# Second attention: normalised rows made by ScalarE instead of VectorE

## What was changed

In the second attention GpSimd computes two more small columns for each pair behind rstd: the product mean * rstd, and its negative, the offset. ScalarE then makes the two rows of the next pair as row * rstd + offset, by two activations (Identity with a scale and a bias for each partition), in its list behind the copy of the weighted values `oT` 1 and in front of the first exponentials of the slot. VectorE no longer makes rows in the slots. The first pair's rows are still made by VectorE, which waits for the offset first. The first attention and the norm ahead of the feed-forward layer are as before.

```diff
@@ -327,8 +327,11 @@
 class Norm:
 
 
-    def __init__(self, name, c, H, sb, sem):
-        self.c, self.H = c, H
+    def __init__(self, name, c, H, sb, sem, shifted=False):
+        self.c, self.H, self.shifted = c, H, shifted
+        if shifted:
+            self.product, self.shift = (sb(name + x, [P, 2], F32) for x in ("product", "shift"))
+            self.product_done, self.shift_done = sem(name + "product_done"), sem(name + "shift_done")
         self.stats = sb(name + "stats", [P, 2, 6], F32)
         self.mv = sb(name + "mv", [P, 2, 2], F32)
         self.vareps = sb(name + "vareps", [P, 2], F32)
@@ -355,6 +358,19 @@
         pool.wait_ge(self.vareps_done, q.val(1, 1))
         pool.tensor_tensor(self.rstd[0:S, :], self.vareps[0:S, :], self.c["neghalf"][0:S, :],
                            ALU.pow).then_inc(self.rstd_done, 1)
+        if self.shifted:
+            pool.wait_ge(self.rstd_done, q.val(1, 1))
+            pool.tensor_tensor(self.product[0:S, :], self.mv[0:S, :, 0], self.rstd[0:S, :], ALU.mult).then_inc(
+                self.product_done, 1)
+            pool.wait_ge(self.product_done, q.val(1, 1))
+            pool.tensor_tensor(self.shift[0:S, :], self.product[0:S, :], self.c["minus1"][0:S, :], ALU.mult).then_inc(
+                self.shift_done, 1)
+
+    def scaled_rows(self, act, q, dst, ready):
+        act.wait_ge(self.shift_done, q.val(1, 1))
+        for s in range(2):
+            act.activation(dst(s), rows_of(self.H, q, s), ACT.Identity, bias=self.shift[0:S, s:s + 1],
+                           scale=self.rstd[0:S, s:s + 1]).then_inc(ready, 1)
 
     def rows(self, dve, q, dst, ready):
         dve.wait_ge(self.rstd_done, q.val(1, 1))
@@ -380,7 +396,7 @@
     SCALE = float(HD) ** -0.5
     NBANK = 4
 
-    norm = Norm(name, c, H, sb, sem)
+    norm = Norm(name, c, H, sb, sem, shifted=not twin)
     xn = sb(name + "xn", [P, 2, D], F32)
 
     HALF = BF16 if twin else F16
@@ -708,6 +724,10 @@
                 act.wait_ge(turned, q.val(DUOS, d + 1))
                 act.activation(pT[d % 2][0:S], psT[0:S, :, 0:S], ACT.Copy).then_inc(pT_done, 1)
 
+            def rows(p):
+                if not (p.last or ended(p)):
+                    norm.scaled_rows(act, p.shift(1), lambda s: xn[0:S, s, :], xn_done)
+
             def exps(p, d):
                 if ended(p):
                     return
@@ -756,6 +776,7 @@
                 copy_out(p, "v", 1)
                 copy_out(p, "v", 2)
                 copy_out(p, "oT", 1)
+                rows(p)
                 exps(p, 0)
                 pT_copy(p, 2, back=True)
                 copy_out(p, "v", 3)
@@ -927,6 +948,8 @@
             if twin:
                 dve.tensor_reduce(second[:], ident[:].rearrange("p (g t d) -> p g t d", t=2, d=HD)[:, :, 1, :], AX.XY,
                                   ALU.add).then_inc(second_done, 1)
+            if norm.shifted:
+                dve.wait_ge(norm.shift_done, 1)
             norm.rows(dve, Pair(0), lambda s: xn[0:S, s, :], xn_done)
             for _, use in banks.front:
                 low_half(None, *use)
@@ -968,7 +991,6 @@
                 largest(p, 0)
                 aggregate(p)
                 low_half(p, "oT", 1)
-                rows(p)
                 mask_scores(p, 1)
                 inverse(p, 0)
                 largest(p, 1)
```

## What the kernel has to compute

```python
def _layernorm(x, axis=-1, eps=1e-05):
    m = jnp.mean(x, axis=axis, keepdims=True)
    v = jnp.var(x, axis=axis, keepdims=True)
    return (x - m) / jnp.sqrt(v + eps)
...
    h = h + _L1_attn_ref(_layernorm(h, axis=-1), L1_attn_w_q, L1_attn_w_k, L1_attn_w_v, L1_attn_w_o)
...
    a = jnp.einsum('nhtd,nhsd->nhts', q, k) / math.sqrt(q.shape[3])
    a = jnp.where(causal_forbidden[None, None], -jnp.inf, a)
    a = jax.nn.softmax(a, axis=3)
    y = jnp.einsum('nhts,nhsd->nthd', a, v).reshape(a.shape[0], t, -1)
    return y @ w_o
```

## Baseline

| | before |
|---|---|
| time, median of 2 runs | 1463.26 us (1462.56 to 1463.96) |
| profiled execution | 1465.73 us, its span 1464.0 us |
| TensorE matmuls busy | 1352.1 us (92%) |
| VectorE busy | 1070.1 us (73%) |
| ScalarE busy | 981.4 us (67%) |
| GpSimd busy | 476.7 us (33%) |

### One profiled run, no edit

How to read it: one execution, slowest core, us unless ns; L and a number is a source line. 1 busy time by engine, 2 the same in 40 slices (tenths; PEclk the granted TensorE clock), 3 DMA queues, 4 the chain that set the end, 5 groups by cost and what they waited for, 6 DMA issues and landing times. The chain is left out here.

```text
span 1464.0 us, 40313 instructions
## 1 busy us (share of the span) xinstructions
PE 1352.1 (92%) x14362; PEld 1165.3 (80%) x14362; DVE 1070.1 (73%) x2357; ACT 981.4 (67%) x3470; POOL 476.7 (33%) x534
## 2 busy tenths in 40 slices
PE   7599999999489999999998999999999999985878
PEld 5488888887389999999997788888888888874755
DVE  2488888887477777777774577777777777765975
ACT  2299999999247554445445577777777777773964
POOL 4055555444312121212120123222232322234945
PEclk9799999999699999999999899999999999998965
DMA  9111111000200000000000000000000000000012
GB/s 235 42 40 38 37 37 35 31 16 14 78 9 16 7 14 8 14 7 14 7 7 1 1 2 1 0 0 0 0 0 0 0 0 0 0 2 1 0 33 70
DMA packets 17853, 29.93 MB, mean 20 GB/s; under 512 B 3816, under 2 KB 8648, under 8 KB 17672
## 3 DMA queue, kind: packets, MB, share of 16 engines
q1 hardware_dynamic: 16264, 26.72, 6.2%
q0 software_dynamic: 1536, 2.53, 0.6%
HBM read 24.27 MB, written 3.74 MB: 19 GB/s over the span
## 5 line engine op out<-in xcount | busy, mean ns | idle before, releaser
L1216 ACT ACTIVATE f_silu<-f_psD 128x228 f32<-128x228 f32 x256 | 92.3, 361 | 176.1 <-PE f_psD L277 174.8
L720 ACT ACTIVATE a_E<-a_E,a_rmax 114x114 f32<-114x114 f32 x512 | 191.9, 382 | 22.9 <-DVE a_rmax L836 22.9
L1346 DVE TENSOR_TENSOR f_hid<-f_silu,f_psW 128x228 f32<-128x228 f32 x256 | 99.5, 389 | 85.1 <-ACT f_silu L1216 68.1
L793 POOL TENSOR_TENSOR a_E<-a_E,a_rinv 114x912 f32<-114x912 f32 x64 | 111.3, 1739 | 145.0 <-DVE a_rinv L857 145.0
L877 DVE TENSOR_TENSOR a_qkT_low<-a_psM,a_qkT_high 128x456 f16<-128x456 f32 (+1 forms) x192 | 119.4, 622 | 40.7 <-ACT a_qkT_high L683 28.5
L793 POOL TENSOR_TENSOR f_x<-f_x,a_rinv 114x912 f32<-114x912 f32 x64 | 108.8, 1710 | 118.4 <-DVE a_rinv L857 118.4
L275 PE MATMUL a_psM<-a_xT_high,a_late_high 128*128 128x228 f16 x512 | 136.5, 267 | 10.4 <-DVE a_qkT_low L877 8.4
L683 ACT ACTIVATE a_qkT_high<-a_psM 128x456 f16<-128x456 f32 (+1 forms) x160 | 87.3, 546 | 87.1 <-PE a_psM L277 80.9
L718 ACT ACTIVATE f_x<-f_x 114x114 f32<-114x114 f32 x512 | 144.0, 289 | 0.0
L275 PE MATMUL f_psU<-f_late_high,f_hid_high 128*114 128x256 bf16 x512 | 142.2, 278 | 1.0 <-DVE H L1366 0.2
L277 PE MATMUL f_psU<-f_late_high,f_hid_low 128*114 128x256 bf16 x512 | 139.8, 273 | 0.0
(11 more groups left out here) (256 smaller groups left out, 4308.9 us busy)
## 6 DMA issues: line engine op xcount, KB each, us to landing
a_next_piece<-f_late_dram SPq DMA_DIRECT2D x16, 256.0 KB, 2.7
a_after_piece<-a_late_dram SPq DMA_DIRECT2D x16, 256.0 KB, 2.9
f_next_piece<-a_late_dram SPq DMA_DIRECT2D x16, 256.0 KB, 2.7
out_dram<-H SPq DMA_DIRECT2D x32, 114.0 KB
f_x<-patches_dram SPq DMA_DIRECT2D x9, 384.0 KB, 11.1
H<-tok_rows SPq DMA_DIRECT2D x36, 32.0 KB, 4.2
raw_a_qk<-a_qk_dram SPq DMA_DIRECT2D x1, 1024.0 KB, 14.7
tok_W<-tok_W_dram SPq DMA_DIRECT2D x1, 768.0 KB, 4.5
```

The costliest lines, as they stand in the source:

```text
L720: m = act.activation(x, x, ACT.Exp, bias=rmax[d][0:S, n:n + 1], accum_out=total)
L793: pool.tensor_tensor(E[d][0:S], E[d][0:S], rinv[d][0:S, :].unsqueeze(2).to_broadcast([S, 8, S]), ALU.mult).then_inc(scaled, 1)
L1216: act.activation(act_s[j % 2][:].rearrange("p s k -> p (s k)"), psD[j % 2][:, 0:PAIR], ACT.Silu).then_inc(silu_done, 1)
L1346: dve.tensor_tensor(hid[j % 2][:].rearrange("p s k -> p (s k)"), act_s[k][:].rearrange("p s k -> p (s k)"), psW[k][:, 0:PAIR], ALU.mult).t ...
```

## A guess before measuring

TensorE was taken to set the pace in the second attention; 15 slots x 1.45 us of stall = 22 us, plus 0.5 us at the start, on 1463.3 gave 1485.5, say 1485 us, range 1473 to 1493.

## Timing with the edit

Change in run time: +2.2%.

| | before | after |
|---|---|---|
| time, median of 2 runs each | 1463.26 us | 1494.47 us (1494.15 to 1494.79) |
| ratio to before | | 1.0217, 95% interval 1.0192 to 1.0241 |
| span of the profiled execution | 1464.0 us | 1493.0 us |
| TensorE matmuls busy | 1352.1 us | 1355.3 us |
| VectorE busy | 1070.1 us | 1040.1 us |

The kernel became 2.2% slower, although VectorE lost 30 us of work and ScalarE gained only 11.5 us.

A forecast was written before the change was run, and what follows sets the result against it.

The forecast's parts named there:

- TensorE sets the pace, and VectorE's time is not short: Second attention: TensorE's only frequent wait on another engine is 12 of about 0.6 us; VectorE's 2.32 us of row making is not limiting.
- The offset is late: Before ScalarE's first exponentials: root ends at 912.42, two small GpSimd operations end near 912.95; exponentials previously began at 911.25.
- The delay reaches TensorE through the last value copy, whose bank the third block of weighted values needs: Value copy ends near 918.1, not 915.64; of the 2.45 us delay 1.0 is slack, 1.45 us a TensorE stall.
- The two scaled copies take 0.7 us: ScalarE's two row copies of 256 columns, estimated between 0.39 us (114 columns) and 0.58 us (512) each, overlapping a little.
- A stall costs what it lasts: TensorE's stall in fifteen row-making slots: 15 x 1.45 = 22 us, with little idle time behind it to win back.
- The first pair waits for the offset as well: Start of the second attention: the first pair's wait for the offset adds 0.5 us.
- over 2% slower needs the offset or the copies half a microsecond later still: Case of the whole kernel ending over 2% slower, through a later offset or later copies; chance 0.17.

## Review

### Why the prediction had the direction and the cause right and the size wrong

The kernel went from 1463.3 to 1494.5 us, 31.2 us more; 22.3 us more were forecast (1485 us), with a range that ended at 1493 us. The main cause of the outcome is the place of the row making in ScalarE's list. In front of the first exponentials of each slot (the steps for one pair of sequences) ScalarE now waits for the offset and makes the two rows, and behind them in its list stands the value copy that frees a PSUM bank for TensorE. So TensorE stands still in each slot, and the clock falls behind every third of these stalls. With the same operations moved behind those exponentials the kernel took 1463.1 us, 0.9986 of the kernel before.

- **TensorE sets the pace, and VectorE's time is not short.** Right. VectorE lost 2.1 us of work in each slot, and in the kernel with the rows behind the exponentials a slot changed by 0.05 us (31.76 for 31.81).
- **The offset is late.** Right. The forecast had it 0.53 us behind the end of the reciprocal root; the trace shows 0.55 us. With that wait alone, and the rows left on VectorE, the kernel took 1475.8 us and a slot 0.84 us more.
- **The delay reaches TensorE through the last value copy, whose bank the third block of weighted values needs.** Right. The trace of the changed kernel has TensorE waiting for this copy 13 times, 23.9 us in all; before it has no such wait. The forecast worked the start of that block out backwards as 916.65 us, and so gave the copy 1.0 us to spare. The trace of TensorE before has it at 916.67:

```profile
916.67 1.00 PE L584 MATMUL a_psM<-a_pT,a_v 114*64 114x114 f32 x16
```

- **The two scaled copies take 0.7 us.** Mis-sized. They take 0.59 us each and start 0.50 us apart, so that they hold the exponentials up by 1.0 us. They were bracketed by the exponential of 114 columns (0.39 us) and the value copy of 512 (0.58 us); two of these make 0.78 to 1.16 us less the overlap, so 0.7 us lay at the lower end of that bracket. And columns are not all that an activation costs. Here both the scale and the bias are read from a column of memory, one value for each partition, and each of the two costs time, as the last section shows. The forecast also left out 0.14 us from the offset's end to the first copy. The exponentials so begin 2.85 us later in a slot, where 2.45 us were forecast, and a slot is 1.79 us longer (33.60 for 31.81), not 1.45 us. Over 15 slots that difference would be 5 us.
- **A stall costs what it lasts.** Wrong: the forecast added the stalls up by their length and had no term for the clock behind them. In four of the twelve slots from the third to the fourteenth the granted clock is 0.54 for 3.6 us behind the stall (nearly all of it at the lower level, 1.2 GHz), and such a slot takes 35.2 us. That is 4 x 1.6 = 6.4 us. With TensorE's idle time partly filled by repeated transposes the stall's end stayed where it was, the slots stayed at 33.6 us, all at the full clock, and the kernel took 1490.8 us, 1.0185 of before. The forecast said that over 2% slower needs the offset or the copies half a microsecond later still; they came 0.40 us later, and the clock did the rest.
- **The first pair waits for the offset as well.** Right: 0.5 us were forecast, and the stretch in front of the first slot grew by 0.50 us.

The two missed terms add 5.1 + 6.4 = 11.5 us to the 22.3; slots 0 and 1, which grew by 1.5 and 0.5 us only, and the end of the program give some of it back, to 29.0 us between the profiled spans (the profiled execution of the kernel before took 2.5 us more than its median, so that the medians lie 31.2 us apart). In slot 1 TensorE waits 0.75 us only for the value copy, and its wait for the low halves fell from 0.90 to 0.53 us. Why the wait for the copy is shorter there, and where the 1.15 us in the feed-forward layer come from, stays open.

The place of a step was worth more than its engine: the same rows cost 31 us in front of eight exponentials and nothing behind them.

### What to carry to other kernels

Before work is moved to an engine with idle time, read what stands behind the new place in that engine's list and when its result is first asked for: here the rows were ready 1 us before the transposes asked for them (918.0 and 919.1 us in one slot), while the value copy behind them came 1.9 us too late. An engine with fixed order that waits for a late input delays all that follows, so a late input belongs as far back in the list as its user allows. Where TensorE sets the pace, a new idle stall can cost more than its length, since a stretch at the lower clock may follow it.

### What the runs showed of the hardware

**A scale or a bias read from a column costs an activation 0.08 to 0.09 us.** The exponentials of the two attentions have the same shape, and both also sum their rows; the second's have a bias column (`a_rmax`), the first's, named `f_x` in the trace, have none. The groups of the page of before:

```profile
L720 ACT ACTIVATE a_E<-a_E,a_rmax 114x114 f32<-114x114 f32 x512 | 191.9, 382 | 22.9 <-DVE a_rmax L836 22.9
L718 ACT ACTIVATE f_x<-f_x 114x114 f32<-114x114 f32 x512 | 144.0, 289 | 0.0
```

They take 382 and 289 ns: 93 ns for one column. In the first attention some copies of queries and keys have a scale column (`a_second`) and others of the same shape have none; the groups by shape, before, from 50 to 560 us:

```profile
L681 ACT ACTIVATE a_qkT_high<-a_psM,a_second 128x456 bf16<-128x456 f32 x32 | 20.2, 630 | 6.4 <-PE a_psM L563 6.4
L683 ACT ACTIVATE a_qkT_high<-a_psM 128x456 bf16<-128x456 f32 x32 | 17.5, 548 | 6.1 <-PE a_psM L563 6.1
```

That is 82 ns for the scale column (with Identity in place of Copy). The rows here have two columns; the group of the changed kernel from 878 to 1288 us:

```profile
L372 ACT ACTIVATE a_xn<-H,a_shift,a_rstd 114x256 f32 x24 | 13.1, 593 | 33.7 <-POOL a_shift L366 33.7
```

The page "ScalarE: Activation LUTs" of the Trainium skill, section "What ACT_TABLE_LOAD costs", states 186 ns plus 0.833 ns for each element, about 93 ns more for each operand read from a column, and an overlap of about 93 ns between neighbours. By it, 256 elements with two columns would take an estimated 186 + 213 + 186 = 585 ns, and the trace agrees with 593 ns, 0.50 us apart.

**A stretch at the lower clock followed some stalls and not others of the same length.** In the changed kernel TensorE stood idle for 1.91 to 1.95 us in each of the slots 2 to 14, and the 1.2 GHz stretch came behind every third of these stalls. With the wait alone, and with the repeated transposes, where TensorE stood still for about 1.0 and 0.8 us a slot, it came in none of the slots 2 to 13. What picks the stall was not tested.

**More instructions in a loop can cost instruction fetches.** With 48 repeated score matmuls a slot and their weight loads the instruction queue's packets rose from 30 to 85 and TensorE stood still for up to 2.3 us in every second slot. With 12 repeated transposes a slot neither happened. That the one caused the other is the likely reading and was not tested apart.
